# Mixer preparation moved up by a unit, weight splits moved away from row scaling, and the sums cleared earlier

## Chip, cores and metric

One NeuronCore of a Trainium2 chip runs the whole program in one launch. The metric is the device time of that launch in microseconds (us); the kernel before takes 1580.05 us, the median of three runs.

## What is computed

Two layers follow each other on 2048 tokens of 512 columns (4 sequences of 512), each as `x = x + layer(layernorm(x))`. All matrices are float32 inputs.

```python
# first layer
h = rmsnorm(x)
xp, z = split(h @ W_in.T)                       # 1024 + 1024 columns
y = silu(causal_conv4(xp) + conv_b) * silu(z)
x = x + y @ W_out.T                             # the mixer
x = x + relu(rmsnorm(x) @ W_mlp1.T) @ W_mlp2.T  # the MLP, 2048 wide
# second layer: 16 experts of width 352, 6 of them for each token, and a shared one of width 704
probs = softmax(x @ gate_w.T)
y = sum(probs[e] * expert_e(x) for e in top6(probs + gate_b))
out = y + shared_expert(x)
```

An expert is `(silu(x @ w1.T + b1) * (x @ w3.T + b3)) @ w2.T + b2`.

## The kernel before

**Tiles.** The tokens are four blocks of 512. Every matrix product runs as three float16 products: a value is held as a high part and the low part that the rounding left, and three of the four products of parts are added in PSUM. So each weight is *split* once: it is loaded as float32 into one of two `staged` buffers (`load_w`, L446), ScalarE writes the high part (L941), VectorE the low part (L1140). The activations of a block stand transposed in `xt`, again as high (ScalarE, L1039) and low part (VectorE, L1493).

**Units.** A unit `("U", n)` is one chunk of hidden columns of one block: in the mixer (units 0 to 31) 24 matmuls of the up projection into one of two slots of `ring` (L677), then convolution and gates on ScalarE and VectorE (L1051 to L1082, L1206, L1220, L1224). In the MLP units (32 to 63) there is a relu on ScalarE (L1063) and L1506 on VectorE. `("D", n)`, the down projection of the unit into `downs` (L688), follows two or three units later. A mixer pass `(MIX, g)` has four units for each block and two passes, so units 0 to 3 are pass 0 of block 0, 4 to 7 of block 1, 16 to 19 pass 1 of block 0. The last D of a pass is followed by `("evac", n)`: VectorE adds `downs` to `acc` (L1530), and the next pass's first D waits for it.

**Ahead of a block's first unit.** `("stats", b)` computes mean and variance on VectorE (L1148, L1151), `("root", 2)` the root on ScalarE (L904), `("norm", b)` the scales of layernorm and rmsnorm together on VectorE (L1167 to L1174), `("nat", 0, b)` writes the scaled rows into `nat` on ScalarE (L915), and two steps `("T", 0, b, h)` transpose half of the columns each (L720). A T takes a slot of `ring` like a unit, so the next but one of units and transposes waits until its low part is taken (`freed`). `("center", b)` writes the layernorm's result over `acc` (ScalarE, L915). `("squares", 1, b)`, `("scale", 1, b)` and `("nat", 1, b)` (L1191, L1198, L1015) do the like for the MLP, and `("X", b)` adds the input's rows, loaded into `xin`, to `acc` (L1487).

**What sets the order.** `plan()` writes one list of steps by hand. For each unit n there are four lists, and the order is `first[n]`, the D steps that are due, `before[n]`, the unit, `mid[n]`, `("V", n-1)` (the gate of the mixer unit before, with a piece of an expert's weights in it where one is listed), `after[n]`. All engines walk this list and do their part of each step in that order, so a step that waits holds what is behind it on its engine. SP walks it too: at a split it stores the piece just split, if it is an expert's, and loads the weights two splits further on.

**Experts' weights.** They are split in 64 pieces of 544 KB (and the shared expert's second part in 4) during mixer and MLP, and written back to DRAM (`e_split`). `MIX_PIECES` lists the units that have a piece in the mixer; the others are spread over 31 units of the MLP and after. In the second layer each group of 128 (token, expert) rows is gathered from DRAM, run through its expert and added to `sums_at` in DRAM by an indirect DMA; 111 such slots are run. `sums_at` has to be zero before: `clear_sums` on SP writes 4 MB of zeros out of SBUF (L468 to L471), at unit 36 in the kernel before, after VectorE cleared the source at unit 34 (L1501; the source is the convolution's `xpad`, which is free by then).

Of the kernel before, what the change touches and what calls it, by code (L numbers as in the profile page):

```python
# [14 lines left out]
D = 512  # L15
KD = D // P
T = 2048
# [16 lines left out]
MIX, MLP, SHARED = range(3)  # L34
# [16 lines left out]
EAT = 4 * WCOLS - EBUFS * 2 * ECOLS  # L51
PARTS = 4
PIECE = ECOLS // PARTS
MIX_PIECES = (13, 15, 16, 17, 18, 20, 22, 23, 26, 27, 30, 31)
N_STAGED = 16 + SHARED_UNITS[0]
N_PIECES = E * PARTS + 2 * SHARED_UNITS[1]
N_SPLITS = N_STAGED + N_PIECES
# [7 lines left out]
def plan():  # L65
# [16 lines left out]
    at = {u[:4]: n for n, u in enumerate(units)}  # L82
    ahead = at[SHARED, 1, 0, 0]

    first, before, mid, after = ({n: [] for n in range(ahead + 2)} for _ in range(4))
    after[0] += [("split", 2), ("stats", 1)]
    before[1].append(("root", 2))
    mid[1] += [("norm", 1), ("split", 3)]
    mid[2].append(("nat", 0, 1))
    after[5].append(("consts", 1))  # L90
    for b in range(2, NB):
        u = at[MIX, 0, b, 0] - 3
        after[u - 1].append(("stats", b))
        before[u].append(("root", 2))
        mid[u].append(("norm", b))
        after[u].append(("nat", 0, b))
    for b in range(NB):
        u = at[MIX, 0, b, 0]
        after[u + 4].append(("center", b))
        if b:  # L100
            first[u - 1].append(("T", 0, b, 0))
            first[u].append(("T", 0, b, 1))
    for b in range(NB):
        u = at[MIX, 1, b, 3] + 5
        after[u].append(("squares", 1, b))
# [11 lines left out]
            after[last + 6 + part].append(("places", b, part))  # L117
    for part in range(2):
        after[at[MLP, 1, NB - 1, 3] + 9 + part].append(("slots", part))
    for w, u in enumerate((7, 11, 13, 15, 19, 21, 25, 29, 35, 38, 41, 44)):  # L120
        after[u].append(("split", 4 + w))
    for j, u in enumerate((51, 54, 57, 60)):
        after[u].append(("split", 16 + j))
# [1 line left out]
    for p in range(N_PIECES):  # L125
        late = p - len(MIX_PIECES)
        u = MIX_PIECES[p] if late < 0 else at[MLP, 0, 0, 0] + late * 31 // (N_PIECES - len(MIX_PIECES))
# [11 lines left out]
    for u in range(ahead - 2):  # L139
        due[u + (3 if u <= mixed else 2)] += down(u)  # L140

    steps = [("stats", 0), ("root", 2), ("norm", 0), ("split", 0), ("T", 0, 0, 0), ("T", 0, 0, 1), ("consts", 0), ("split", 1)]
    for n in range(ahead):
        if n == mixed:
            steps.append(("V", n - 1, None))
# [16 lines left out]
def layer(nc, x, w_mix, w_mlp, w_shared, w_moe, b_moe, conv, gate_w, gate_b, out_bias, out):  # L162
    units, N_AHEAD, steps, tail = plan()
# [16 lines left out]
    N_MIX, N_MLP = (sum(unit[0] == kind for unit in units) for kind in (MIX, MLP))  # L180
# [17 lines left out]
    with ExitStack() as ctx:  # L198
# [3 lines left out]
        def sem(name):  # L202
# [7 lines left out]
        rows = sb("rows", [P, 2, NT, D])  # L210
        xin, nat = rows[:, 0], rows[:, 1]
# [5 lines left out]
        xpad = sb("xpad", [P, 2, TAPS - 1 + TB + 1])  # L217
        ident = sb("ident", [P, P])
        convp = sb("convp", [P, 8, TAPS + 1])
        stats = sb("stats", [P, NT, 6])  # L220
# [55 lines left out]
                                                                                                  a=2)  # L276
        blank = weights[:, 0, 0, 4 * COLS[MIX]:4 * COLS[MIX] + 4 * COLUMNS].bitcast(I32).rearrange(
            "p (q a) -> p q a", a=2)
        zeros = xpad[:].rearrange("p a n -> p (a n)")[:, 0:2 * D]
        weight_k = pair_i[:, :, :, :, 1].bitcast(F32)  # L280
        ob = weights[0:BIAS_ROWS, 1, 1, 0:2 * D].bitcast(F32)

# [70 lines left out]
        zeroed = sem("zeroed")  # L353
        zeros_set = sem("zeros_set")
# [60 lines left out]
        def _(sp):  # L415
# [9 lines left out]
            def load_x(b):  # L425
                sp.dma_start(xin, x[b * TB:(b + 1) * TB, :].rearrange("(t p) d -> p t d", p=P)).then_inc(x_loaded, 16)
# [98 lines left out]
            for step in steps:  # L525
                kind = step[0]
                if kind == "split":
                    i = seq_of[step[1]]
                    if step[1] >= N_STAGED:
                        store_piece(i)  # L530
                    load_w(i + 2)
                    if i < 2:
                        load_first(i + 2)
                elif kind == "center" and step[1] + 1 == NB:
                    load_x(0)
                elif kind == "X" and step[1] + 1 < NB:
                    sp.wait_ge(x_added, step[1] + 1)
                    load_x(step[1] + 1)
                elif kind == "final":
                    store_f(step[1])  # L540
                elif kind == "slots" and step[1]:
                    load_table()
                elif kind in ("U", "V"):
                    if step[2] is not None:
                        i = seq_of[step[2]]
                        store_piece(i)
                        load_w(i + 2)
                    if kind == "U" and step[1] == N_MIX + 4:
                        clear_sums()
            for j in range(EBUFS):  # L550
                load_expert(j)
# [19 lines left out]
        def _(pool):  # L571
# [14 lines left out]
                      allow_small_or_imprecise_dtypes=True).then_inc(pool_step, 1)  # L586
            pool.iota(blank[:, :, 0], pattern=[[0, COLUMNS]], base=T, channel_multiplier=1).then_inc(pool_step, 1)
            pool.memset(blank[:, :, 1], 0).then_inc(pool_step, 1)
            pool.wait_ge(pool_step, 9)

            pool.wait_ge(w_ready, 4)
# [522 lines left out]
        def _(dve):  # L1114
# [351 lines left out]
            def walk(order):  # L1466
                for step in order:
                    kind = step[0]
                    if kind == "split":
                        split_low(step[1])  # L1470
                    elif kind == "stats":
                        b = step[1]
# [11 lines left out]
                    elif kind == "X":  # L1484
                        b = step[1]
# [3 lines left out]
                    elif kind == "T":  # L1489
                        _, n, b, h = step  # L1490
# [4 lines left out]
                    elif kind == "U":  # L1495
                        u = step[1]
                        ph, g, b, c, _ = units[u]
                        item = item_of[step[:2]]
                        s = ring_slot(item)
                        if u == N_MIX + 2:  # L1500
                            dve.memset(zeros, 0.0).then_inc(zeros_set, 1)  # L1501
                        if ph == MIX:
                            mixer_conv(u)
                        elif ph == MLP:
# [15 lines left out]
                    elif kind == "evac":  # L1520
                        u = step[1]
                        ph, g, b, c, _ = units[u]
# [110 lines left out]
```

## Time and profile before

| what | value |
|---|---|
| median of three runs | 1580.05 us (1579.39 to 1583.19) |
| profiled execution | 1585.0 us |
| its span in the trace | 1583.3 us |
| mean granted clock of TensorE | 0.987 |
| mixer, MLP and shared units ahead of the slots | 0 to 790 us |
| the 111 slots | 790 to 1522 us |

The times of the runs are of unprofiled executions; all rows come from the one profiled execution. In a row of the timeline the first number is the start in us from the span's start, the second the duration; in square brackets stands how long the engine was idle before, and what released it. PE is TensorE's matmul, PEld its weight load, DVE VectorE, ACT ScalarE, POOL GpSimd, SP the engine that issues DMAs. The end of a matmul group is modelled, and groups overlap by some 0.2 us, so lengths of stretches are best taken from start to start. PEclk is the granted clock as a share of the full 2.4 GHz.

### The profile page before, as it was taken

How to read it: one execution, taken by the hardware profiler on the slowest of the kernel's cores; microseconds unless marked ns; L12 is line 12 of the kernel's file. 1: busy time of each engine (PE TensorE's matmuls, PEld its weight loads, DVE VectorE, ACT ScalarE, POOL GpSimd, SP SyncE). 2: the span in 40 equal slices, each digit the busy share in tenths (PEclk: the TensorE clock that was granted, in tenths of full speed). 3: DMA queues.
4: the chain of work that ended last, by engine and by line, in shares of the span. 5: the costliest groups of instructions: out<-in, count | busy, mean ns of one | idle time of the engine just before them, and what ended most of it. 6: DMA issues, size and time to landing. Idle time of an engine off the chain costs nothing.

```text
span 1583.3 us, 26799 instructions
## 1 busy us (share of the span) xinstructions
PE 1507.8 (95%) x8356; PEld 823.5 (52%) x8357; DVE 815.9 (52%) x1534; ACT 593.4 (37%) x896; POOL 409.1 (26%) x446
## 2 busy tenths in 40 slices
PE   4989999998999999999999999999899999999998
PEld 2444444443444454444466666566556666666643
DVE  7576776755453567566344444334334444444435
ACT  5565656533232353331123333233233333333321
POOL 0000000000000003357334444344334444444410
PEclk9999999998999999999999999999999999999999
DMA  7002442378665666200454654876874664444444
GB/s 227 10 14 69 166 138 84 125 239 327 223 218 189 238 229 202 68 28 1 152 166 88 146 86 81 229 204 146 258 188 85 145 151 79 86 85 81 79 87 160
DMA packets 84388, 220.79 MB, mean 139 GB/s; under 512 B 11892, under 2 KB 12916, under 8 KB 83304
## 3 DMA queue, kind: packets, MB, share of 16 engines
q1 hardware_dynamic: 56232, 161.15, 29.7%
q0 software_dynamic: 28096, 58.84, 20.8%
q8 instruction: 37, 0.61, 0.2%
q14 instruction: 23, 0.19, 0.0%
HBM read 140.16 MB, written 79.79 MB: 139 GB/s over the span
## 4 chain that ended last, share of the span: by engine, by line
PE 72%; DMA 11%; DVE 8%; ACT 5%; issue 3%; POOLq 1%; POOL 0%; SPq 0%; DVEq 0%; ACTq 0%
PE ring L677 21%; PE ring L786 20%; PE downs L688 14%; PE downs L805 11%; DMA sums_at<-rows,pair_now 8%; PE ring L775 2%; DMA staged<-w_moe 2%; PE ring L795 2%; DVE moe L1140 1%; PE ring L720 1%; DVE acc L1530 1%; DVE tmp L1206 1%; ACT rows L915 1%; PE ring L697 1%; DVE weights L1140 1%
## 5 line engine op out<-in xcount | busy, mean ns | idle before, releaser
L677 PE MATMUL ring<-xt,weights 128*128 128x512 f16 x2016 | 452.6, 381 | 11.2 <-DVE xt L1493 5.8
L786 PE MATMUL ring<-weights,moe 128*128 x2664 | 416.6, 313 | 1.8 <-POOLq L630 1.3
L786 PEld LDWEIGHTS ring<-weights,moe 128*128 128x128 f16 x2664 | 260.0, 98 | 131.7 <-issue 4.1
L677 PEld LDWEIGHTS ring<-xt,weights 128*128 128x128 f16 x2016 | 196.5, 98 | 250.6 <-DVE xt L1493 8.2
L688 PE MATMUL downs<-weights,hidden 128*128 128x512 f16 x1392 | 317.6, 383 | 8.4 <-DVE acc L1530 8.4
L599 POOL DMA_INDIRECT place_at<-pair_i,table_i x96 | 94.1, 980 | 634.3 <-DVE table_i L1339 606.2
L805 PE MATMUL downs<-weights,moe 128*128 x999 | 236.7, 383 | 14.6 <-DVE moe L1426 14.6
L688 PEld LDWEIGHTS downs<-weights,hidden 128*128 128x128 f16 x1392 | 136.6, 98 | 174.0 <-issue 15.7
L640 POOL DMA_INDIRECT sums_at<-rows,pair_now x111 | 177.3, 1597 | 145.5 <-ACT rows L988 96.2
L1426 DVE TENSOR_TENSOR moe<-ring,moe 128x384 f16<-128x384 f32 x111 | 61.9, 557 | 246.0 <-ACT moe L981 246.0
L805 PEld LDWEIGHTS downs<-weights,moe 128*128 128x128 f16 x999 | 98.1, 98 | 110.5 <-issue 18.8
L988 ACT ACTIVATE rows<-downs,pair_now 128x512 f32<-128x512 f32 x111 | 76.3, 687 | 209.1 <-PE downs L805 108.2
L620 POOL DMA_INDIRECT rows<-f_rows,pair_now x111 | 113.8, 1026 | 90.0 <-POOL pair_now L616 85.9
L976 ACT ACTIVATE moe<-moe 128x352 f32<-128x352 f32 x111 | 55.1, 496 | 192.2 <-DVE moe L1414 192.2
L1417 DVE SCALAR_TENSOR_TENSOR h<-ring,staged 128x352 f32<-128x352 f32 x111 | 58.0, 523 | 105.5 <-PE ring L786 105.4
L1140 DVE SCALAR_TENSOR_TENSOR moe<-staged,moe 128x1088 f16<-128x1088 f32 (+1 forms) x68 | 85.6, 1267 | 42.9 <-ACT moe L941 42.0
L1206 DVE SCALAR_TENSOR_TENSOR tmp<-xpad,convp,tmp 128x512 f32<-128x512 f32 x96 | 72.1, 752 | 57.2 <-ACT tmp L1054 45.4
L971 ACT ACTIVATE moe<-ring 128x512 f16<-128x512 f32 x111 | 66.0, 594 | 86.5 <-PE ring L775 86.5
L941 ACT ACTIVATE moe<-staged 128x1088 f16<-128x1088 f32 (+1 forms) x68 | 73.0, 1088 | 61.8 <-DMA staged<-w_moe 56.5
L1506 DVE SCALAR_TENSOR_TENSOR hidden<-ring,hidden 128x1024 f16<-128x1024 f32 x32 | 39.1, 1221 | 103.0 <-ACT hidden L1063 102.9
L1414 DVE SCALAR_TENSOR_TENSOR moe<-ring,staged 128x352 f32<-128x352 f32 x111 | 58.2, 524 | 61.8 <-PE ring L786 50.9
L616 POOL COPY pair_now<-rows 128x2 int32 x111 | 24.4, 220 | 206.6 <-PE ring L775 195.1
(187 smaller groups left out, 1164.8 us busy)
## 6 DMA issues: line engine op xcount, KB each, us to landing
staged<-w_moe SPq DMA_DIRECT2D x64, 544.0 KB, 4.8
e_split<-moe SPq DMA_DIRECT2D x64, 544.0 KB, 3.4
weights<-e_split SPq DMA_DIRECT2D x16, 1408.0 KB, 7.8
weights<-e_split SPq DMA_DIRECT2D x16, 768.0 KB, 6.8
staged<-w_mlp SPq DMA_DIRECT2D x8, 1024.0 KB, 5.9
staged<-w_mix SPq DMA_DIRECT2D x8, 768.0 KB, 5.8
staged<-b_moe SPq DMA_DIRECT2D x16, 352.0 KB, 8.6
rows<-x SPq DMA_DIRECT2D x4, 1024.0 KB, 7.7
```

What stands on the lines that cost most here:

```text
L599: pool.indirect_dma_start(place_at, bass.IndirectOffsetOnAxis(ap=table_i[:, b, t, k:k + 1].bitcast(U32), axis=0), pair_i[:, b, t, k, :], N ...
L620: pool.indirect_dma_start(xrow[:, i % 2, :], None, f_rows, bass.IndirectOffsetOnAxis(ap=pair_now[:, i % PAIRS, 0:1].bitcast(U32), axis=0)) ...
L640: pool.indirect_dma_start(sums_at, bass.IndirectOffsetOnAxis(ap=pair_now[:, i % PAIRS, 0:1].bitcast(U32), axis=0), yout[:, i % 2, :], None ...
L677: mm = pe.matmul(ring[:, 2 * slot + m, :], w_of(pw, w0, P), rows_t(px, k), start=(k == 0 and n == 0), stop=(k == KD - 1 and n == 2))
L688: mm = pe.matmul(downs[:, t, :], hidden[:, hslot, ph, c, t * P:(t + 1) * P], w_of(pw, UP + c * D, D), start=(first and c == 0 and n == 0), ...
L786: mm = pe.matmul(ring[:, m, 0:HE], xs[:, i % 2, px, k * P:(k + 1) * P], expert(j, (2 * k + m) * HE, HE, pw), start=(k == 0 and n == 0), st ...
L805: mm = pe.matmul(downs[:, i % 2, :], hid[:, i % 2, ph, c * P:(c + 1) * P], expert(j, EUP + c * D, D, pw), start=(c == 0 and n == 0), stop= ...
L941: act.activation(dst, staged[:, i % 2, 0:cols], ACT.Copy, scale=WS).then_inc(w_high, 1)
L971: act.activation(xs[:, i % 2, 0, :], ring[:, 2, :], ACT.Copy).then_inc(r_xhi, 1)
L988: act.activation(yout[:, i % 2, :], downs[:, i % 2, :], ACT.Copy, scale=pair_now[:, i % PAIRS, 1:2].bitcast(F32)).then_inc(r_y, 1)
L1140: dve.scalar_tensor_tensor(out=low, in0=staged[:, i % 2, 0:cols], scalar=WS, in1=high, op0=ALU.mult, op1=ALU.subtract).then_inc(w_ready, 1)
L1206: ins = dve.scalar_tensor_tensor(out=tmp[:, u % 2, :], in0=xpad[:, u % 2, tap:tap + TB], scalar=convp[:, cc, tap:tap + 1], in1=tmp[:, u % ...
```

## The change

The steps ahead of a block's first unit are moved. For block 1 the statistics stand in front of U0, root and norm behind U0, the scaling behind U1. For blocks 2 and 3, with u the block's first unit, statistics stand behind unit u−5 (before: u−4), root, norm and scaling at u−4 (before: u−3), and the two transposes ahead of units u−2 and u−1 (before: u−1 and u). Block 1's transposes stay where they were, ahead of U3 and U4. The centring of a block moves from behind unit u+4 to behind unit u+3. Splits 4 to 11, the weights of the mixer's second pass and the MLP's first, get new units: split 10 leaves unit 25, where block 0 is scaled for the MLP, for unit 23, and split 11 leaves 29 for 27. Ten pieces stand in the mixer in place of twelve, so that the MLP stretch has two more. The zeros for `sums_at` come from the first half of `xin` (the residual's buffer), cleared by GpSimd at the start; SP issues the clearing at unit 4, and the residual's first load waits for it.

```diff
--- before.py
+++ after.py
@@ -51,7 +51,7 @@
 EAT = 4 * WCOLS - EBUFS * 2 * ECOLS
 PARTS = 4
 PIECE = ECOLS // PARTS
-MIX_PIECES = (13, 15, 16, 17, 18, 20, 22, 23, 26, 27, 30, 31)
+MIX_PIECES = (14, 16, 17, 18, 20, 21, 22, 26, 30, 31)
 N_STAGED = 16 + SHARED_UNITS[0]
 N_PIECES = E * PARTS + 2 * SHARED_UNITS[1]
 N_SPLITS = N_STAGED + N_PIECES
@@ -83,23 +83,22 @@
     ahead = at[SHARED, 1, 0, 0]
 
     first, before, mid, after = ({n: [] for n in range(ahead + 2)} for _ in range(4))
-    after[0] += [("split", 2), ("stats", 1)]
-    before[1].append(("root", 2))
-    mid[1] += [("norm", 1), ("split", 3)]
-    mid[2].append(("nat", 0, 1))
-    after[5].append(("consts", 1))
+    after[0] += [("split", 2), ("root", 2), ("norm", 1)]
+    mid[1].append(("nat", 0, 1))
+    after[1].append(("split", 3))
+    after[4].append(("consts", 1))
+    first[3].append(("T", 0, 1, 0))
+    first[4].append(("T", 0, 1, 1))
     for b in range(2, NB):
-        u = at[MIX, 0, b, 0] - 3
-        after[u - 1].append(("stats", b))
-        before[u].append(("root", 2))
-        mid[u].append(("norm", b))
-        after[u].append(("nat", 0, b))
+        u = at[MIX, 0, b, 0]
+        after[u - 5].append(("stats", b))
+        before[u - 4].append(("root", 2))
+        mid[u - 4].append(("norm", b))
+        after[u - 4].append(("nat", 0, b))
+        first[u - 2].append(("T", 0, b, 0))
+        first[u - 1].append(("T", 0, b, 1))
     for b in range(NB):
-        u = at[MIX, 0, b, 0]
-        after[u + 4].append(("center", b))
-        if b:
-            first[u - 1].append(("T", 0, b, 0))
-            first[u].append(("T", 0, b, 1))
+        after[at[MIX, 0, b, 3]].append(("center", b))
     for b in range(NB):
         u = at[MIX, 1, b, 3] + 5
         after[u].append(("squares", 1, b))
@@ -117,7 +116,7 @@
             after[last + 6 + part].append(("places", b, part))
     for part in range(2):
         after[at[MLP, 1, NB - 1, 3] + 9 + part].append(("slots", part))
-    for w, u in enumerate((7, 11, 13, 15, 19, 21, 25, 29, 35, 38, 41, 44)):
+    for w, u in enumerate((9, 12, 13, 15, 19, 20, 23, 27, 35, 38, 41, 44)):
         after[u].append(("split", 4 + w))
     for j, u in enumerate((51, 54, 57, 60)):
         after[u].append(("split", 16 + j))
@@ -139,7 +138,7 @@
     for u in range(ahead - 2):
         due[u + (3 if u <= mixed else 2)] += down(u)
 
-    steps = [("stats", 0), ("root", 2), ("norm", 0), ("split", 0), ("T", 0, 0, 0), ("T", 0, 0, 1), ("consts", 0), ("split", 1)]
+    steps = [("stats", 0), ("root", 2), ("norm", 0), ("split", 0), ("T", 0, 0, 0), ("T", 0, 0, 1), ("consts", 0), ("split", 1), ("stats", 1)]
     for n in range(ahead):
         if n == mixed:
             steps.append(("V", n - 1, None))
@@ -276,7 +275,7 @@
                                                                                                   a=2)
         blank = weights[:, 0, 0, 4 * COLS[MIX]:4 * COLS[MIX] + 4 * COLUMNS].bitcast(I32).rearrange(
             "p (q a) -> p q a", a=2)
-        zeros = xpad[:].rearrange("p a n -> p (a n)")[:, 0:2 * D]
+        zeros = rows[:, 0, 0:2].rearrange("p t n -> p (t n)")
         weight_k = pair_i[:, :, :, :, 1].bitcast(F32)
         ob = weights[0:BIAS_ROWS, 1, 1, 0:2 * D].bitcast(F32)
 
@@ -532,6 +531,7 @@
                     if i < 2:
                         load_first(i + 2)
                 elif kind == "center" and step[1] + 1 == NB:
+                    sp.wait_ge(zeroed, 16 * 3)
                     load_x(0)
                 elif kind == "X" and step[1] + 1 < NB:
                     sp.wait_ge(x_added, step[1] + 1)
@@ -545,7 +545,7 @@
                         i = seq_of[step[2]]
                         store_piece(i)
                         load_w(i + 2)
-                    if kind == "U" and step[1] == N_MIX + 4:
+                    if kind == "U" and step[1] == 4:
                         clear_sums()
             for j in range(EBUFS):
                 load_expert(j)
@@ -586,6 +586,7 @@
                       allow_small_or_imprecise_dtypes=True).then_inc(pool_step, 1)
             pool.iota(blank[:, :, 0], pattern=[[0, COLUMNS]], base=T, channel_multiplier=1).then_inc(pool_step, 1)
             pool.memset(blank[:, :, 1], 0).then_inc(pool_step, 1)
+            pool.memset(zeros, 0.0).then_inc(zeros_set, 1)
             pool.wait_ge(pool_step, 9)
 
             pool.wait_ge(w_ready, 4)
@@ -1497,8 +1498,6 @@
                         ph, g, b, c, _ = units[u]
                         item = item_of[step[:2]]
                         s = ring_slot(item)
-                        if u == N_MIX + 2:
-                            dve.memset(zeros, 0.0).then_inc(zeros_set, 1)
                         if ph == MIX:
                             mixer_conv(u)
                         elif ph == MLP:
```

## Rows read from the trace of the kernel before

**Rows 1.** The page, part 1: busy time of each engine over the span

```profile
PE 1507.8 (95%) x8356; PEld 823.5 (52%) x8357; DVE 815.9 (52%) x1534; ACT 593.4 (37%) x896; POOL 409.1 (26%) x446
```

**Rows 2.** Waits, 0 to 145 us: engine, line, released by; us, times, longest

```profile
PE ring L720 <- ACT rows L915: 11.3, 3, 9.4
...
PE ring L677 <- DVE xt L1493: 5.8, 5, 2.4
```

**Rows 3.** Waits of PE, 140 to 640 us, the same columns

```profile
PE downs L688 <- DVE acc L1530: 8.2, 5, 2.5
PE ring L720 <- DVE xt L1493: 7.4, 1, 7.4
```

**Rows 4.** Timeline of the other engines, 0 to 60 us

```profile
2.76 0.32 POOL L588 MEMSET weights<- 128x257 int32 x1
...
21.36 2.32 DVE L1206 SCALAR_TENSOR_TENSOR tmp<-xpad,convp,tmp 128x512 f32<-128x512 f32 x3
...
25.79 2.47 DVE L1148 BATCH_NORM_STATS2 stats<-acc 128x6 f32<-128x512 f32 x4
...
28.79 0.16 DVE L1155 TENSOR_SCALAR small<-mv 128x4 f32<-128x4 f32 x1
...
33.02 0.17 DVE L1167 RECIPROCAL norms<-small 128x4 f32<-128x4 f32 x1
...
38.39 2.33 DVE L1206 SCALAR_TENSOR_TENSOR tmp<-xpad,convp,tmp 128x512 f32<-128x512 f32 x3 [0.46 <-ACT tmp L1054]
38.72 2.92 ACT L915 ACTIVATE rows<-acc,norms 128x512 f32<-128x512 f32 x4
...
55.22 0.63 ACT L1082 ACTIVATE hidden<-h 128x512 f16<-128x512 f32 x1 [0.97 <-DVE h L1220]
...
56.79 1.22 DVE L1493 TENSOR_TENSOR xt<-ring,xt 128x1024 f16<-128x1024 f32 x1 [0.22 <-ACT xt L1039]
```

**Rows 5.** Timeline of PE, 0 to 145 us: start, us, instruction, idle before it

```profile
41.79 1.94 PE L720 MATMUL ring<-ident,rows 128*128 128x128 f32 x8 [9.39 <-ACT rows L915]
...
47.75 5.34 PE L677 MATMUL ring<-xt,weights 128*128 128x512 f16 x24
...
58.07 4.06 PE L677 MATMUL ring<-xt,weights 128*128 128x512 f16 x18 [0.22 <-DVE xt L1493]
...
95.84 4.06 PE L677 MATMUL ring<-xt,weights 128*128 128x512 f16 x18 [2.35 <-DVE xt L1493]
...
132.29 5.66 PE L677 MATMUL ring<-xt,weights 128*128 128x512 f16 x18 [2.36 <-DVE xt L1493]
```

**Rows 6.** Windows 132 to 134 us: PE, PEld, DVE, ACT, POOL, PEclk, DMA share, GB/s

```profile
132.00:134.00 2.00, 1.71 (x5) 0.62 (x6) 0.23 (x1) 0.00 (x0) 0.00 (x0) 0.54 0.89 283
```

**Rows 7.** Timeline around the first row scaling, 226 to 300 us

```profile
247.12 2.29 DVE L1140 SCALAR_TENSOR_TENSOR weights<-staged,weights 128x2048 f16<-128x2048 f32 x1 [3.56 <-ACT weights L941]
...
249.32 2.48 DVE L1530 SCALAR_TENSOR_TENSOR acc<-downs,acc 128x512 f32<-128x512 f32 x4
...
254.22 5.35 PE L677 MATMUL ring<-xt,weights 128*128 128x512 f16 x24 [1.32 <-DVE tmp L1206]
```

**Rows 8.** Timeline, 312 to 400 us

```profile
324.52 0.91 DVE L1501 MEMSET xpad<- 128x1024 f32 x1 [0.28 <-DVE acc L1530]
...
354.37 0.85 SPq L468 DMA_DIRECT2D sums_at<-xpad  x1
...
388.92 1.97 PE L720 MATMUL ring<-ident,rows 128*128 128x128 f32 x8 [7.44 <-DVE xt L1493]
...
397.99 2.32 PE L677 MATMUL ring<-xt,weights 128*128 128x512 f16 x10
```

**Rows 9.** DMA issues by line: KB each, median us to landing

```profile
sums_at<-xpad SPq DMA_DIRECT2D x1, 4096.0 KB, 14.8
```

**Rows 10.** Chain of waits, 340 to 390 us: start, us, what

```profile
342.42 4.76 DMA staged<-w_moe
...
359.85 14.33 DMA staged<-w_moe
```

## Prediction

> **What bounds the kernel now.** I read the page first: TensorE is busy 95% of the span, every other engine about half of it or less [rows 1]. So the time is TensorE's work plus its waits, and a change of order can only touch the waits and the stretches at the lower clock. The views of waits, read by stretch, then say where TensorE waits in the part that the change reorders. Up to 145 us it waits 11.3 us in three transposes for rows that ScalarE scales (L915), 9.4 of them in one, and 5.8 us for the low halves of xt (L1493) [rows 2]. From 140 to 640 us it waits 8.2 us for the sums' evacuation (L1530) and once, 7.4 us, for xt [rows 3]. The rest of TensorE's time there is a fixed cadence: a mixer unit is an up part of 5.18 us and a down part of 2.59 us, 7.77 us together, and one half of a block's transposes 0.87 us (starts of the PE timeline; the 5.34 and 1.04 of its rows count the drain too). I write U for an up part, D for a down part, and T(b,h) for the transposes of half h of block b.
>
> **The change, part by part.**
>
> *Start: block 1 moved up.* VectorE takes the statistics of block 1 before the convolution of U0. They last 3.16 us, from 25.79 to the end of the row at 28.79 [rows 4]; there they stood behind the convolution and split 2. So the end of split 2 moves to where the statistics ended, 29.0 us, and U2, which waits for it, starts there (its predecessor ends at 27.1, a new wait of 1.9 us). In return the scales follow at once: the norm needs 1.25 us (33.02 to the split at 34.19, the row's start plus seven more small ones) [rows 4], so they are there at 30.2, and ScalarE's four scaling instructions take 2.92 us [rows 4]: rows ready at 33.2, before U2 ends at 34.2. T(1,0), which started at 41.79 after 9.39 us idle [rows 5], then waits for nothing. U3 is held next, by the convolution of U2, whose place in the ring it takes. VectorE does the same work up to there as before, in another order; it ended at 40.72 (38.39 + 2.33) [rows 4]. ScalarE has the scaling more in front of it (up to 2.9 us later), VectorE fewer gaps (up to 2.2 us earlier); laid out instruction by instruction I get 40.2, and take 40.5. U3 started at 47.75 [rows 5]: **7.2 us** gained, between 4 and 9.5.
>
> *What is late next.* Statistics of block 2 and the centring of block 0 moved from behind U4 to behind U3, ahead of T(1,1)'s evacuation. ScalarE is through with U3's hidden rows some 2.8 us after U3 ends (55.85, the end of L1082's row, against 53.1) [rows 4]; then come the centring, priced as the scaling of the same shape, 2.92, the high half of xt 1.0 and the low half 1.22 [rows 4]. From U3's end at 45.7 that makes 53.6. U4 uses block 1's second half, and its first six matmuls are done at 50.5: a wait of about 3 us where there were 0.22 [rows 5]. **2.7 us** lost, between 0 and 4. The centring is what does it; the queue behind it is VectorE's T(1,1), then U4's convolution, which nobody waits for that early.
>
> *Blocks 2 and 3.* Their transposes now stand a unit before the block is used, so 7.77 us lie between T(b,1) and U(b): the waits of 2.35 and 2.36 us in front of U8 and U12 [rows 5] go, and so do the 1.9 us of the two other waits for ScalarE (11.3 less 9.4 [rows 2]), since the scaling too is a unit and a half ahead. The evacuation of block 0 no longer stands with the scaling of block 2 and the late constants in one unit, which frees about 1 us in front of U7. VectorE's fullest new unit, U9 (convolution and hidden rows 3.7, a split 1.75, xt 1.2, evacuation 2.5), sums to 9.2 us against 7.77, once, with the lighter U10 behind it: at most 0.2. And U12 ran its 18 matmuls in 5.66 instead of 4.06 us [rows 5], at a granted clock of 0.54 [rows 6], which is the lower level, 1.2 GHz: 1.6 us that go with the wait before it. Sum, less the 0.2, **9.0 us**, between 6.5 and 9.5.
>
> *TensorE's clock at the start.* In the new order TensorE has three gaps of 2 to 3 us between 27 and 54 us. The trace shows a gap of 2.35 us after which the matmuls kept their length and one of 2.36 us after which they did not [rows 5], so I charge one such stretch, 1.6 us, to the start (none to three). The Trainium skill, "TensorE: Matmul & The Clock Gate", section on the HAM clock gate, says that the number of matmuls on the slow clock differs from run to run because the gate's counting runs freely; by it these gaps may cost different amounts in different runs, and the sum would be 1.6 us better or some worse by chance alone. The two gaps of equal length agree with that.
>
> Start in all: 7.2 − 2.7 + 9.0 − 1.6 = **11.9 us** (5 to 15). A layout by TensorE's starts puts U7 at 77.3 and, six cadences of 7.77 and two T of 0.87 on, U13 at 125.7 against 140.4: 14.7, less the clock charge 13.1. I take 12.5.
>
> *Splits away from the row scaling.* Splits 10 and 11 stood between block 0's (1's) scaling and the evacuation in U25 and U29. The low half lasts 2.29 us and waits 3.56 us for ScalarE, which first scales rows, so the evacuation begins at 249.32 [rows 7]. The D behind it waits 2.5 us, one of five such waits [rows 3], and the next U starts at 254.22 after another 1.32 [rows 7]. Without the split VectorE is free at 243.6, evacuates until 246.0, and TensorE runs through: T at 246.58, D at 247.4, U at 250.0. That is 4.2 us, twice: **8.2 us** (7 to 8.4). In their new places, U23 and U27, VectorE has 3.7 + 2.29 (+ 1.22 for xt in U27) = 7.2 us of 7.77; should that cover fail it costs the overhang, under 1 us.
>
> *The sums cleared early.* SP issued the 4 MB of zeros at 354.37 [rows 8], between the loads of expert pieces; they took 14.8 us [rows 9], and a piece's load issued at 359.85 took 14.33 us where the one at 342.42 took 4.76 [rows 10]. The pieces' chain (load, ScalarE, VectorE, next load) reached T(3,0)'s evacuation so late that T(3,1) started 7.44 us late, at 388.92 [rows 3, 8]. Without the wait U40 would start at 387.4 (381.5 + 0.87 + 5.18 with T and D); it started at 397.99 [rows 8]: 10.6 us hang on it, 3.1 of them by the clock after the gap. Moved behind U4, the zeros are issued at about 38 us, when split 3 is done; SP has the mixer's last early load in front of them and none behind until split 4 in U9, so nobody waits; the store of the blank table on POOL's queue shares the engines, and its first reader comes hundreds of us later. Of the 14.33 us some 9.5 go. But two pieces fewer go into the mixer, and in U37 and U38 one more stands ahead of T(3,0)'s evacuation; laid out with loads of 4.8 to 6.5 us that evacuation ends at 383.1, 1.8 us after TensorE wants it. I take **8 us** (4.5 to 10.6).
>
> *Small edits.* POOL clears 1,024 columns before anything else waits for it: 257 columns take 0.32 us [rows 4], so about 1.2 us, between 3 and 4.5 us, while VectorE waits for x. If it did hold somebody the cost is that 1.2 us. VectorE's memset of 0.91 us [rows 8] goes; TensorE ran through it: nothing. x of block 1 is read 4.4 us earlier than it was (21.4, where U0's convolution started, against 25.79) [rows 4]; if it lands later than that, at most 4.4 us are lost, and the span's start shows full DMA engines, so I keep that end. The residual's load now waits for the clearing, over 200 us after its end: nothing.
>
> **Sum.** 12.5 + 8.2 + 8 = 28.7 us. The profiled execution took 1585.0 us (span 1583.3 and 1.7 around it), so its like would take 1556.3. It is 4.95 us above the median of the runs; all terms lie ahead of 400 us and don't hang on what made it longer, so the median moves by the same: 1580.05 − 28.7 = **1551.3 us**. Bounds together: 34 us at most (1546), 16.5 if every term comes out at its low end (1563.5).
>
> **Rivals.** (a) *The backlog keeps the wait in U38.* The two moved pieces put the pieces' chain as late as the clearing did. For it: one more piece stands in just that place, and half a link of 8.7 us [rows 10] is its price. Against: 9.5 us leave the chain. The clearing gives nothing: 20.7 us, **1559.3**. Chance 0.10. (b) *The start only changes its wait.* The gaps hold the clock at 1.2 GHz from 29 to 54 us, where 17.4 us of matmuls would take as much again, 15.8 more than charged: the start gives −3.3, the sum 12.9, **1567.2**. Against it: two and a half units of unbroken matmuls stand before the first gap, and the gaps are a quarter of the 9.39 us one. Chance 0.07. (c) *Slower: pieces set the pace.* In the MLP stretch the chain of piece loads, now with two more, outlasts TensorE. A link costs 8.7 us there (two from 342.42 to 359.85) [rows 10]. It ends above the old time once four links (34.8 us) fall on TensorE; with five, 43.5 us, **1594.9**. Against it: of the 8.2 us of waits for L1530 [rows 3] only 2.2 lie past 400 us, with nearly as many pieces. Chance 0.02. (d) *Nothing arrives at the end*, the routed part swallowing the lead: its first loads wait for splits and matmuls that all move with the lead. **1580**, chance 0.01. The forecast has 0.80.
>
> **Numbers.** About 0.3%, 4.7 us, is what a measurement can tell from no change. Range 1546 to 1560: it reaches to (a) and leaves out (b), (c), (d) and part of the forecast's tails. Faster 0.97, same 0.01, slower 0.02.
>
> **What would show it.** T(1,0) near 34 us with no idle before it, U3 near 40.5, U4's last 18 matmuls after a wait of 3 us; no wait for xt before U8 and U12; U13 near 127 instead of 140.4; no wait for L1530 in U26 and U30; the clearing at 38 to 55 us and no load of a piece over 9 us near 360; the wait before T(3,1) under 3 us. The prediction is wrong if U3 starts after 44, if the granted clock stays low from 29 to 54 us, or if TensorE waits over 5 us before T(3,1).

## The result, and the profile after

The changed kernel took 1565.0 us (median of 4 runs, 1563.6 to 1571.0) against 1581.6 for the kernel before (4 runs); the ratio is 0.9903, with a 95% interval of 0.9883 to 0.9924. By the ratio that is about 15 us less, where 28.7 were forecast; the range given was 1546 to 1560 us. The profiled execution has a span of 1563.7 us against 1583.3, 19.6 us less.

TensorE's busy time on the page is 1.7 us less than it was [rows 1], so the gain is in its waits:

```profile
PE 1506.1 (96%) x8356; PEld 823.3 (53%) x8357; DVE 816.0 (52%) x1533; ACT 594.1 (38%) x896; POOL 410.8 (26%) x447
```

Its longest waits up to 145 us, without the first one for the scaled rows of block 0 (11.6 us, 12.0 before); line numbers are higher by one here. They answer to [rows 2]:

```profile
PE ring L678 <- DVE xt L1494: 4.0, 3, 3.0
...
PE ring L678 <- DVE tmp L1207: 3.0, 2, 1.9
...
PE ring L678 <- DVE weights L1141: 1.3, 1, 1.3
...
PE ring L721 <- ACT rows L916: 0.9, 1, 0.9
```

And from 140 to 640 us, which answer to [rows 3]:

```profile
PE ring L721 <- ACT rows L916: 6.1, 2, 3.3
...
PE downs L689 <- DVE acc L1529: 3.6, 3, 1.6
PE ring L721 <- DVE xt L1494: 3.5, 1, 3.5
...
PE ring L678 <- DVE hidden L1505: 1.8, 2, 1.1
```

The 9.4 us wait for scaled rows at the start is gone, and of the five waits for the sums' evacuation (8.2 us) three are left (3.6). But there is a second wait for ScalarE's rows (2.9 us) besides the one of 3.3 us, which was there before as well, and T(3,1) still waits 3.5 us for xt. Where that is, TensorE's timeline shows; here is the start, answering to [rows 5]:

```profile
33.39 1.04 PE L721 MATMUL ring<-ident,rows 128*128 128x128 f32 x8
...
39.63 5.35 PE L678 MATMUL ring<-xt,weights 128*128 128x512 f16 x24 [1.92 <-DVE tmp L1207]
...
52.79 5.75 PE L678 MATMUL ring<-xt,weights 128*128 128x512 f16 x18 [3.05 <-DVE xt L1494]
...
100.02 1.06 PE L721 MATMUL ring<-ident,rows 128*128 128x128 f32 x8 [0.89 <-ACT rows L916]
...
113.75 5.35 PE L678 MATMUL ring<-xt,weights 128*128 128x512 f16 x24 [1.07 <-DVE tmp L1207]
```

T(1,0) starts at 33.39 without a wait and U3 at 39.63, 8.1 us sooner than before. U4's last 18 matmuls wait 3.05 us and then last 5.75 us in place of 4.06: the slow clock (granted 0.50 from 54 to 56 us). T(0,3,0) at 100.02 waits 0.9 us, U11 at 113.75 1.1 us. Then from 145 to 600 us:

```profile
238.96 5.34 PE L678 MATMUL ring<-xt,weights 128*128 128x512 f16 x24
...
365.65 1.09 PE L721 MATMUL ring<-ident,rows 128*128 128x128 f32 x8 [3.48 <-DVE xt L1494]
...
373.45 5.34 PE L678 MATMUL ring<-xt,weights 128*128 128x512 f16 x24
...
525.35 7.98 PE L678 MATMUL ring<-xt,weights 128*128 128x512 f16 x24 [0.70 <-DVE hidden L1505]
```

U27 starts at 238.96 with no wait (it waited at 254.22 [rows 7]). T(3,1) of the MLP starts at 365.65 after 3.48 us (388.92 after 7.44 [rows 8]), and U40 at 373.45, 24.5 us sooner than before. And then 7 us of that are given back in one place (24.5 us ahead at U40, 17.5 us at the transposes T(0,1) of the second layer, after this). The first transposes of the second layer start at 523.27 after 2.86 us of idle time, and the unit behind them lasts 7.98 us. In the five us of that unit the granted clock was 0.50 (columns as in [rows 6]):

```profile
525.00:530.00 5.00, 4.65 (x11) 1.65 (x12) 3.83 (x4) 1.94 (x3) 0.00 (x0) 0.50 0.86 273
```

To measure the terms against each other it helps to take one mark for each stretch: the start of the transposes T(0,0) for the MLP, of T(2,0) for the MLP, and of the second pair of transposes of the second layer. Their starts in each profiled execution:

| kernel | MLP T(0,0) | MLP T(2,0) | between | second layer T(0,1) | between |
|---|---|---|---|---|---|
| before | 246.58 | 320.60 | 74.0 | 555.88 | 235.3 |
| changed | 235.49 | 301.15 | 65.7 | 538.35 | 237.2 |
| difference | −11.1 | | −8.4 | | +1.9 |

The first stretch holds the start (forecast 12.5), the second the splits (8.2), the third the clearing (8). The third is where the forecast broke. Behind 540 us nothing is lost: the first slot's matmuls start at 776.3 us against 793.9, 17.6 us sooner, and from there to the end of the span it is 787.4 us against 789.4. So the 9.1 us that the profiled execution is short of the forecast are 1.4 in the start and 9.9 in the third stretch, less 0.2 in the splits and 2.0 behind the first slot.

### The profile page after: what moved, and what is told of

The parts are those of the page before. It is cut to its first block, busy times and chain, and to the rows that moved or that the text cites. A ratio compares the mean times of both kernels' runs of the same rounds, so it can differ in the third digit from the quotient of the medians.

```text
span 1563.7 us, 26800 instructions
## 1 busy us (share of the span) xinstructions
PE 1506.1 (96%) x8356; PEld 823.3 (53%) x8357; DVE 816.0 (52%) x1533; ACT 594.1 (38%) x896; POOL 410.8 (26%) x447
## 4 chain that ended last, share of the span: by engine, by line
PE 76%; DMA 9%; DVE 7%; ACT 4%; issue 2%; POOLq 0%; SPq 0%; POOL 0%; DVEq 0%; ACTq 0%
PE ring L678 23%; PE ring L787 21%; PE downs L689 15%; PE downs L806 11%; DMA sums_at<-rows,pair_now 7%; PE ring L776 3%; PE ring L796 2%; DMA staged<-w_moe 1%; DVE moe L1141 1%; PE ring L721 1%; DVE stats L1149 1%; DVE acc L1529 1%; ACT rows L916 1%; PE ring L698 1%; DVE hidden L1505 1%
## 5 line engine op out<-in xcount | busy, mean ns | idle before, releaser
L678 PE MATMUL ring<-xt,weights 128*128 128x512 f16 x2016 | 454.9, 382 | 11.6 <-DVE xt L1494 4.0
L621 POOL DMA_INDIRECT rows<-f_rows,pair_now x111 | 113.6, 1024 | 91.1 <-POOL pair_now L617 85.9
```

What stands on the lines that cost most here:

```text
L621: pool.indirect_dma_start(xrow[:, i % 2, :], None, f_rows, bass.IndirectOffsetOnAxis(ap=pair_now[:, i % PAIRS, 0:1].bitcast(U32), axis=0)) ...
L678: mm = pe.matmul(ring[:, 2 * slot + m, :], w_of(pw, w0, P), rows_t(px, k), start=(k == 0 and n == 0), stop=(k == KD - 1 and n == 2))
```

## The experiments

Theories: **backlog**: the two expert pieces that the change moves out of the mixer stand ahead of work that TensorE waits for, in U38 and in U52, and that costs the missing gain. **Lead**: TensorE now runs ahead of what the loads can deliver, whichever pieces stand where. All experiments keep the computation whole. They ran on three chips, each time beside the kernel before, whose median was 1583.6 us beside e1 to e4, 1579.4 beside e5 to e8 and 1581.1 beside c1 and e9 to e11; so times of different groups are compared by their ratios.

**e1_pieces12**: the changed kernel with twelve pieces in the mixer.

```diff
-MIX_PIECES = (14, 16, 17, 18, 20, 21, 22, 26, 30, 31)
+MIX_PIECES = (10, 14, 16, 17, 18, 20, 21, 22, 24, 26, 30, 31)
```

> The changed kernel with twelve pieces in the mixer again (units 10, 14, 16, 17, 18, 20, 21, 22, 24, 26, 30, 31), everything else as changed. Theory 'backlog': the two pieces pushed into the MLP stretch put one more split ahead of the evacuation in U52 and one more ahead of the transposes' evacuation in U38; then here the wait of 2.86 us before the first transposes of the second layer's block 0 and the slow matmuls behind it go (6.9 us), and the wait of 3.48 us before T(3,1) shrinks below 2 us: about 1556 us, 0.984 of before. Rival 'lead': everything on TensorE comes some 24 us earlier than the loads can follow, whatever the number of pieces; then both waits stay within 1 us of what they were and the time stays at 1565, 0.990.

Measured: 1556.3 us, 0.9832 of before (0.9814 to 0.985). VectorE's evacuation in U52 and the transposes behind it:

```profile
504.43 2.47 DVE L1529 SCALAR_TENSOR_TENSOR acc<-downs,acc 128x512 f32<-128x512 f32 x4
...
516.27 1.04 PE L721 MATMUL ring<-ident,rows 128*128 128x128 f32 x8
```

The evacuation starts 11.8 us before the transposes are due; they wait for nothing. The wait before T(3,1) is 1.49 us. All of this is as backlog had it. Lead falls, for TensorE is further ahead here and waits less.

**e2_clear_only, e3_weights_only, e4_start_only**: the kernel before with one part of the change each, as in the whole diff. e2 has the new source of the zeros, their clearing by GpSimd, the residual's wait and the clearing in unit 4. e3 has the places of splits 4 to 11 and the ten pieces:

```diff
-    for w, u in enumerate((7, 11, 13, 15, 19, 21, 25, 29, 35, 38, 41, 44)):
+    for w, u in enumerate((9, 12, 13, 15, 19, 20, 23, 27, 35, 38, 41, 44)):
```

e4 has all that concerns statistics, scaling, transposes and centring of the mixer's blocks.

> The kernel before with the early clearing alone (zeros from the residual's buffer, issued at unit 4); order and pieces as before. 'Backlog': the wait of 7.44 us before T(3,1) and its slow matmuls go nearly whole, 9 to 10.6 us, and no new wait stands before the second layer's first transposes: about 1571 us, 0.9935. 'Lead': the loads hold TensorE again later, the gain there is under 6 us net: 1575 or more.

Measured: 1574.3 us, 0.9947 (0.9929 to 0.9965). T(3,1) waits 1.57 us, and nothing waits at the second layer's first transposes. The gain by the ratio is 8.4 us, between what the two theories gave, and the interval holds both; it is the two waits that speak for backlog.

> The kernel before with the new units of splits 4 to 11 and the ten mixer pieces alone. Both theories: the waits in U26 and U30 go, 8.2 us. 'Backlog': the wait before T(3,1) grows by about 4 us over 7.44, and a wait of some 7 us (with its slow matmuls) appears before the second layer's first transposes; net within 3 us of before, ratio 0.998 to 1.002. 'Lead' (lead is only 8 us here): no new wait there; about 1573, 0.995.

Measured: 1585.2 us, 1.0015 (0.9997 to 1.0032). The splits' 8 us are there, and lost again: T(3,1) waits 7.02 us and U39 before it 2.96, the second layer's first transposes 3.18.

> The kernel before with the new order of the blocks' preparation alone (statistics, norms, scalings, transposes, centring, constants). Both theories: unit 13 starts 11 us earlier (129.3 in place of 140.4). The splits stay with the row scaling, the clearing stays late. 'Backlog': no new wait before the second layer's first transposes, gain 11 us: about 1570, 0.993. 'Lead': part of the 11 us is given back there or at T(3,1): 1574 or more.

Measured: 1573.5 us, 0.9941 (0.9921 to 0.9961). MLP T(0,0) starts at 235.42, 11.2 us sooner; nothing is given back later.

The parts add up: 0.9947 × 1.0015 × 0.9941 is 0.9903, the changed kernel's ratio. So no effect of the parts on each other shows; their intervals together leave room for some 5 us either way. The part that brings no gain is e3, in which splits and pieces stand together.

**e10_pieces_only**: the kernel before with the ten pieces alone.

```diff
-MIX_PIECES = (13, 15, 16, 17, 18, 20, 22, 23, 26, 27, 30, 31)
+MIX_PIECES = (14, 16, 17, 18, 20, 21, 22, 26, 30, 31)
```

> The kernel before with ten mixer pieces (14, 16, 17, 18, 20, 21, 22, 26, 30, 31) in place of twelve and nothing else. 'Backlog': slower than before: the wait before T(3,1) grows over 7.44 us by 2 to 4, and 7 us are lost at the second layer's first transposes: 9 to 10 us, about 1590, 1.006. Rival (the pieces only cost together with the new units of the splits): no change within 2 us.

Measured: 1591.0 us, 1.0059 (1.0036 to 1.0082): slower by itself. Its TensorE timeline has T(3,1) at

```profile
393.42 1.97 PE L720 MATMUL ring<-ident,rows 128*128 128x128 f32 x8 [9.68 <-DVE xt L1493]
```

and the second layer's first transposes at

```profile
552.64 1.48 PE L720 MATMUL ring<-ident,rows 128*128 128x128 f32 x8 [3.05 <-ACT rows L915]
```

in place of 7.44 us and nothing. So the pieces cost without any of the other edits.

**e9_clear_late**: the changed kernel with the clearing where it was; the zeros come from `xpad` again, cleared by VectorE in unit 34, and the residual's load no longer waits. Of its edit:

```diff
-if kind == "U" and step[1] == 4:
+if kind == "U" and step[1] == N_MIX + 4:
     clear_sums()
```

> The changed kernel with the clearing of the sums where it was (VectorE clears xpad in unit 34, SP issues at unit 36); order, splits and the ten pieces as changed. 'Backlog': the clearing costs more here than alone, since one more piece stands behind it before T(3,0)'s evacuation: the wait before T(3,1) is 11 us or more (3.5 + 9.3 − what overlaps), the rest as in the changed kernel: about 1573 us, 0.995 of before. If the clearing's price is what it is alone (8.6 us), the result is the same within 1 us; if the early place gave nothing, 1565.

Measured: 1570.6 us, 0.9928 (0.9901 to 0.9954). On the same chip ran the changed kernel again, as **c1_changed**.

> The changed kernel once more, as a yardstick on the chip of the three others. Nothing is left open by it: 0.990 of before, with the 2.86 us wait before the second layer's first transposes.

Measured: 1564.4 us, 0.9886 (0.9851 to 0.9921), with a wait of 2.57 us before the second layer's first transposes. The chain of waits of e9:

```profile
344.87 13.54 DMA staged<-w_moe
```

and TensorE's timeline:

```profile
359.28 5.35 PE L676 MATMUL ring<-xt,weights 128*128 128x512 f16 x24 [2.26 <-DVE hidden L1505]
373.25 1.97 PE L719 MATMUL ring<-ident,rows 128*128 128x128 f32 x8 [8.62 <-DVE xt L1492]
```

The clearing stretches a piece's load to 13.54 us again, and TensorE waits 2.26 and 8.62 us in place of c1's 3.09. The third stretch is 243.3 us, 6.1 more than in the first execution of the changed kernel and 10.8 more than in c1. The price of the late clearing alone, 8.7 us (e2), lies between; whether it is higher with the moved pieces these runs don't tell.

The third stretch of the table, over all profiled executions, brings the pieces and the clearing together:

| MLP T(2,0) to second layer T(0,1), us | twelve pieces in the mixer | ten |
|---|---|---|
| cleared in unit 36 | 235.3 (before), 233.0 (e4) | 244.1 (e10), 245.0 (e3), 243.3 (e9) |
| cleared in unit 4 | 226.6 (e2), 226.4 (e1), 226.6 (e8), 226.4 (e11) | 237.2 (changed), 232.5 (c1), 235.5 (e6), 236.8 (e7) |

The early clearing is worth 8.7 us with twelve pieces and nothing else changed (235.3 − 226.6). The two pieces cost 9 to 10 with the late clearing (e10 and e3 against before, e9 against e4) and 6 to 11 with the early one (c1 and changed against e1). The same kernel stands twice in the last cell, 4.7 us apart. Part of that is TensorE's clock: after T(3,1)'s wait the next D lasts 7.03 us in the first execution,

```profile
366.58 7.03 PE L689 MATMUL downs<-weights,hidden 128*128 128x512 f16 x24
```

and 5.34 in c1:

```profile
365.75 5.34 PE L689 MATMUL downs<-weights,hidden 128*128 128x512 f16 x24
```

**e5_piece_behind**: is it the one split in U52?

```diff
-            after[u].append(("split", N_STAGED + p))
+            after[u + (N_STAGED + p == 69)].append(("split", N_STAGED + p))
```

> The changed kernel with one piece's split (the second one of unit 52, the 50th of the pieces) moved behind unit 53, so that it stands behind the evacuation in U52 and not ahead of it; ten pieces in the mixer as changed. If that one split is the cause of the wait before the second layer's first transposes, the 2.86 us wait and the slow matmuls behind it go and the first wait that differs from the changed kernel is that one: about 1558 us, 0.9855 of before, and the wait before T(3,1) stays at 3.5 us. If the backlog of loads as a whole is the cause, moving one piece by one unit leaves at least half of the wait.

Measured: 1562.0 us, 0.9900 (0.9871 to 0.9929). The expected 0.9855 was missed, and by time e5 can't be told from the changed kernel; its runs reach from 1558.8 to 1565.6. The trace is clearer. The first transposes start at 517.80 with no wait, and the second pair at

```profile
530.14 1.09 PE L721 MATMUL ring<-ident,rows 128*128 128x128 f32 x8 [0.95 <-DVE xt L1494]
```

The third stretch lasts 229.2 us, 3.3 less than c1's and 8 less than that of the first trace of the changed kernel. So in the trace the split's place, not the amount of loads, made the 2.9 us wait; 1 us is left, since the split now stands ahead of T(0,0)'s evacuation.

**e7_center_only** and **e6_t_first**: what holds U4?

```diff
# e7
-        after[at[MIX, 0, b, 3]].append(("center", b))
+        after[at[MIX, 0, b, 3] + (b == 0)].append(("center", b))
# e6
-    first[4].append(("T", 0, 1, 1))
+    after[3].append(("T", 0, 1, 1))      # ahead of ("stats", 2) and ("center", 0)
```

> The changed kernel with the centring of block 0 alone back behind U4; the statistics of block 2 stay behind U3. As predicted (the centring holds the high half of T(1,1)): the wait before U4's last 18 matmuls falls from 3.05 us to under 1. Rival (VectorE's statistics, which end at 51.5 us, hold the low half just as long): the wait stays within 0.3 us of 3.05.

Measured in a single run: 1568.9 us. Its timeline at U4:

```profile
51.95 1.22 DVE L1494 TENSOR_TENSOR xt<-ring,xt 128x1024 f16<-128x1024 f32 x1
...
53.22 3.10 PE L678 MATMUL ring<-xt,weights 128*128 128x512 f16 x9 [2.98 <-DVE xt L1494]
```

The wait stays at 2.98 us without the centring: the rival holds.

> The changed kernel with the evacuation of T(1,1) ahead of the statistics of block 2 and the centring of block 0 behind U3. The wait of 3.05 us before U4's last 18 matmuls goes (0.2 left), and with it their slow clock (5.75 in place of 4.06 us): 4.5 us less, about 1560.5 us, 0.9875 of before. If the scales of block 2 come too late instead, a wait before its first transposes takes 1 us of it.

Measured: 1562.3 us, 0.9895 (0.9868 to 0.9922). The wait is 0.22 us and MLP T(0,0) starts at 231.77, 3.7 us sooner than in the changed kernel; a new wait of 0.89 us stands before T(0,2,0). By time this gain does not show: the ratio is that of the changed kernel within the intervals.

**e8_best** and **e11_split4_later**: the changed kernel with e1's twelve pieces and e6's transposes; and that with split 4 a unit later (and the first piece out of its way).

```diff
# e11, against e8
-MIX_PIECES = (10, 14, 16, 17, 18, 20, 21, 22, 24, 26, 30, 31)
+MIX_PIECES = (11, 14, 16, 17, 18, 20, 21, 22, 24, 26, 30, 31)
-    for w, u in enumerate((9, 12, 13, 15, 19, 20, 23, 27, 35, 38, 41, 44)):
+    for w, u in enumerate((10, 12, 13, 15, 19, 20, 23, 27, 35, 38, 41, 44)):
```

> Twelve pieces in the mixer and the evacuation of T(1,1) first, together: the gains of both add, 8.7 and 4.5 us below the changed kernel: about 1552 us, 0.980 of before. If they overlap, not below 1555.

Measured: 1552.3 us, 0.9835 (0.9815 to 0.9856), which misses the expected 0.980 and is no lower than e1's 0.9832. What e6's edit adds to e1's shows in the traces alone: MLP T(0,0) starts at 231.61, 3.8 us sooner than in e1. U4 and U11 in its timeline:

```profile
49.51 4.06 PE L678 MATMUL ring<-xt,weights 128*128 128x512 f16 x18 [0.23 <-DVE xt L1494]
...
109.87 5.35 PE L678 MATMUL ring<-xt,weights 128*128 128x512 f16 x24 [1.07 <-DVE tmp L1207]
```

> The version with twelve pieces and T(1,1)'s evacuation first, and besides split 4 behind U10 in place of U9 (the first mixer piece goes from U10 to U11). The wait of 1.07 us before U11 comes from VectorE's load in U9 (a split of 1.76 us ahead of a transposes' evacuation and the sums'): it goes, 1 us less, about 1551 us, 0.980 of the kernel before. Rival (VectorE only gets through U9 late because U8's scaling holds ScalarE): the wait stays.

Measured: 1551.0 us, 0.9801 (0.9775 to 0.9827), on the chip on which the changed kernel took 1564.4: 13 us less and the lowest ratio here; its interval overlaps those of e8 and e1. U11's wait is gone: from T(0,3,1) to MLP T(0,0) it takes 125.2 us, e8 126.5. The wait of 0.88 us before T(0,3,0) stays; the timeline puts it down to ScalarE's scaled rows, which are block 3's, scaled in U8.

## Why the forecast was wrong

**The clearing's term, and with it the cost of the pieces.** The forecast took 9.5 us off the pieces' chain, gave 1.8 us back for one more piece in U37 and U38, and put the whole term at 8 us. The clearing by itself was sized about right: 10.6 us hung on the wait by the forecast (10.4 by its own terms, since 381.5 + 0.87 + 5.18 is 387.55 and not 387.4), and e2, which moves no piece, gained 8.7 of them with 1.57 us of the wait left. Together with the pieces the third stretch gained −1.9 us in one execution of the changed kernel and +2.8 in the other, where 8 were forecast. The piece in U38 cost more than laid out: T(3,1) waited 3.5 us where 1.8 were expected, and in one of the two executions the slow clock followed. A likely reason, which no experiment isolates, is a load: the 1 MB of split 13, issued 3.5 us behind the residual's load, took 8.86 us (8.47 in c1), by the chain of waits,

```profile
350.14 8.86 DMA staged<-w_mlp
```

where the layout had 4.8 to 6.5 and the median of the eight loads of that size is 6.0. But the step that failed is the one that begins "But two pieces fewer go into the mixer, and in U37 and U38 one more stands": it stopped there. The pieces are spread by a formula over 31 units, so two more shift every one behind them, and in U52 that puts a second split where there was one. The timeline of the changed kernel around U52 shows ScalarE's high halves of the pieces, VectorE's evacuation, ScalarE's scaling and TensorE's transposes:

```profile
505.83 1.10 ACT L942 ACTIVATE moe<-staged 128x1088 f16<-128x1088 f32 x1
...
511.57 1.11 ACT L942 ACTIVATE moe<-staged 128x1088 f16<-128x1088 f32 x1 [4.64 <-DMA staged<-w_moe]
...
513.92 2.48 DVE L1529 SCALAR_TENSOR_TENSOR acc<-downs,acc 128x512 f32<-128x512 f32 x4
...
520.20 2.93 ACT L916 ACTIVATE rows<-acc,small 128x512 f32<-128x512 f32 x4 [0.44 <-DVE small L1162]
...
523.27 1.38 PE L721 MATMUL ring<-ident,rows 128*128 128x128 f32 x8 [2.86 <-ACT rows L916]
```

The same instructions in the trace of the kernel before:

```profile
530.23 1.10 ACT L941 ACTIVATE moe<-staged 128x1088 f16<-128x1088 f32 x1
...
532.71 2.48 DVE L1530 SCALAR_TENSOR_TENSOR acc<-downs,acc 128x512 f32<-128x512 f32 x4
...
538.98 2.93 ACT L915 ACTIVATE rows<-acc,small 128x512 f32<-128x512 f32 x4 [0.44 <-DVE small L1161]
...
544.65 1.04 PE L720 MATMUL ring<-ident,rows 128*128 128x128 f32 x8
```

Before, the piece's split was through 2.5 us after it began, and the evacuation followed at once. The rows were scaled at 541.9 (538.98 + 2.93), and the transposes wanted them at 544.65: a cover of 2.7 us. After, another piece stands behind that one. The loads have two buffers: its load was issued at 506.85, when the split two before it had ended at 506.2; ScalarE waited 4.64 us for it, and the evacuation began 8.1 us after the first piece's high half and not 2.5. These 5.6 us go through statistics, root and scaling (rows ready at 523.1); less the cover they are the wait of 2.86 us, and the clock that fell after the gap makes up most of the rest of the 7 us. Against e1, which has the twelve pieces, the changed kernel's third stretch is 10.8 us longer: 2.1 up to T(3,1), 2.0 behind it, mostly by the clock, the wait of 2.9, and 3.9 from the second layer's T(0,0) to its T(0,1). The forecast had pieces that hold TensorE past 400 us as rival (c), but only as the way to a slower kernel and at 0.02, with the argument that past 400 us only 2.2 us of waits were left. That argument is void: few waits say nothing on how much cover there is. Rival (a), the backlog at U38, came nearer with its 1559.3 us, but it looked at U38 alone.

**The start** came out at 11.1 us, against 12.5. The gain to U3 was 8.1 (7.2 forecast, 4 to 9.5), the wait in front of U4 3.05 us (about 3 forecast), the slow clock behind it 1.7 (1.6 charged). What was missed is small: U11 waits 1.07 us where at most 0.2 were granted to VectorE's full U9, and the wait before T(0,3,0) did not go (0.89 us), since the scaling of block 3 moved by as much as the transposes did. e11 and e8 show the first to be split 4's. One reason was wrong though the number was right, which was luck: the centring was named as what holds T(1,1). The timeline of the changed kernel shows both engines come free within 1 us of each other:

```profile
37.73 0.43 SPq L467 DMA_DIRECT2D sums_at<-rows  x1
...
47.64 2.92 ACT L916 ACTIVATE acc<-acc,norms 128x512 f32<-128x512 f32 x4
...
48.38 2.47 DVE L1149 BATCH_NORM_STATS2 stats<-acc 128x6 f32<-128x512 f32 x4
50.47 1.00 ACT L1040 ACTIVATE xt<-ring 128x1024 f16<-128x1024 f32 x1
...
51.50 1.23 DVE L1494 TENSOR_TENSOR xt<-ring,xt 128x1024 f16<-128x1024 f32 x1
```

ScalarE's centring runs to 50.5 and delays the high half; VectorE's statistics of block 2 run to 51.5 and delay the low half as long. e7 took the centring away and gained nothing, e6 moved both. The clearing was issued where it was laid out, at 37.7 us (about 38), and held nobody.

**The splits away from the row scaling** gave 8.4 us, as forecast (8.2), and no new wait in U23 or U27.

**The transfer to the end** held: the lead at 540 us is the lead at the first slot. Without the piece shift about the sum of the forecast (28.7) is there: e1's profiled span is 28.6 us under that of before, and its ratio makes 26.6 us. That the spans agree to 0.1 us is luck: the start gave less than forecast, and the 8 us had the moved piece's cost taken off already, which e1 does not pay.

**The transfer to the median** was weaker. The profiled executions differ by 19.6 us, the medians by 16.6, the ratio makes 15.3. The forecast said that its terms don't hang on what made the profiled execution longer than the median. But they hold 4.7 us of slow clock read in it (1.6 in U12, 3.1 behind T(3,1)), its mean granted clock was 0.987, and of the 39 runs of the kernel before beside the experiments those at 0.987 or less took 1583.4 to 1589.7 us and those at 0.990 or more 1575.8 to 1581.5. So part of these 4.7 us may be missing from a run at the median; no faster execution of the kernel before was profiled, so how much stays open.

## What to carry to other kernels

When a list is spread by a formula, moving two entries changes the neighbours of all the others; write out the new order to its end and look for each place where an entry has come ahead of something that TensorE waits for. An absence of waits is not slack: read how long the result lay ready before it was used, and compare that with one link of what is put in front of it. Where two engines must both pass before a wait ends, take away both or neither.

## What the runs showed of the hardware

GpSimd's clearing of 1,024 columns took 0.94 us (1.2 estimated), and it did hold VectorE. VectorE's cast of `ident` lasted 1.22 us:

```profile
2.82 1.22 DVE L1560 CAST ident<-ident 128x128 f16<-128x128 f32 x1
...
3.02 0.94 POOL L589 MEMSET rows<- 128x1024 f32 x1
...
3.95 0.09 DVE L1561 MEMSET prior<- 128x40 uint32 x1
```

In the kernel before it lasted 0.34 us:

```profile
2.82 0.34 DVE L1561 CAST ident<-ident 128x128 f16<-128x128 f32 x1
```

It ended at 3.16 there and at 4.04 here. Both times that is 0.08 us behind the end of GpSimd's last memset, of 257 columns before (2.76 + 0.32 [rows 4]) and of 1,024 columns here (3.02 + 0.94), so the 0.34 us may hold a wait as well. VectorE would have waited for x until 4.71 us anyway, so nothing was lost. The Trainium skill, "SBUF — State Buffer", section "Who interferes with whom", says that VectorE and GpSimd share a pair of ports by an exclusive lock, that a cast can enter a mode which needs it, and that whoever issues first has it for the whole instruction while the other is blocked. The cast that ends with the memset, both times, agrees with the blocking. The order does not settle itself by the rows: the cast's row begins behind the start of the memset at 2.76 and ahead of that of the memset at 3.02, and it ends behind both.

TensorE's clock fell after gaps of 2.9 us (520.4 to 523.3) and of 3.5 us (T(3,1)). In the second profiled execution of the same kernel it stayed up after a gap of 3.09 us at T(3,1) (granted 1.00 from 364 to 370 us) and fell after one of 2.57 us at the second layer's first transposes (granted 0.51 from 520 to 523 us). The price of such a fall has a spread of its own: 1.7 us at T(3,1), the difference between a D of 7.03 and one of 5.34; and from T(0,0) to T(0,1) of the second layer, 11.2 us before, 3.9 more in one execution and 1.7 in the other, with a further wait of 0.70 us in the dearer one.
